# Reordering the opening of a fused pre-norm attention and ternary FFN kernel

## The diff under test

Five things move, and no arithmetic does. The first group of dummy products has 8 in place of 11. GpSimd makes both low halves of the first transposed x, then `rstd1` (before: one half, `rstd1`, the other half), and adds the bias to all four tiles of x at once, ahead of `y_lo`. VectorE centres W_q ahead of the products with rstd. With the FFN of batch 0, VectorE takes all four q(1) tiles out of PSUM and computes the second hidden tile ahead of both `k_lo`, and the hidden tile 3 ahead of the normalisation of q. TensorE puts the third up/gate tile between the first down product and the sum of k. ScalarE makes `hid_hi` of tile 3 ahead of the copies of `kxT`; in later batches its order and VectorE's stay as they were.

```diff
@@
 TERNARY_EPS = 1e-8
 ACT_SCALE = 1024.0
 HID_SCALE = 0.5
-WARM_PRODUCTS = 11
+WARM_PRODUCTS = 8
 HID_BUFS = 3
 MAGIC = 1.5 * 2.0 ** 23
 
@@
                 pool.wait_ge(s_var2, b + 1)
                 nc.gpsimd.tensor_tensor(rstd2[:], var2[:], minus_half[:], ALU.pow).then_inc(s_rstd2, 1)
 
-            def low_of_xT(b, halves=range(DH)):
-                for h in halves:
+            def low_of_xT(b):
+                for h in range(DH):
                     pool.wait_ge(s_xT_hi, b * DH + h + 1)
                     nc.gpsimd.tensor_tensor(xT_lo[:, b % 2, h], xt_raw[:, b, h], xT_hi[:, b % 2, h].bitcast(F32),
                                             ALU.subtract).then_inc(s_xT_lo, 1)
@@
                 for t in range(T):
                     nc.gpsimd.tensor_tensor(y_lo[:, t], y[:, t], y_hi[:, t].bitcast(F32), ALU.subtract).then_inc(s_y_lo, 1)
 
-            def x_and_bias(b, tiles=range(T)):
-                for t in tiles:
+            def x_and_bias(b):
+                for t in range(T):
                     nc.gpsimd.tensor_tensor(xb[:, t], rows(x_all, b)[:, t], bo_all, ALU.add).then_inc(s_xb, 1)
 
             def round_weight(n, raw):
@@
                 nc.gpsimd.tensor_tensor(hid_lo[:, i], hid[:, i], hid_hi[:, i], ALU.subtract).then_inc(s_hid_lo, 1)
 
             pool.wait_ge(filled, 1)
-            low_of_xT(0, (0,))
+            low_of_xT(0)
             rstd1_of(0)
-            low_of_xT(0, (1,))
             pool.wait_ge(wq_hi_done, 1)
             nc.gpsimd.tensor_tensor(flat(wq_lo[:]), flat(wq_c[:]), flat(wq_hi[:]).bitcast(F32), ALU.subtract).then_inc(wq_lo_done, 1)
             pool.wait_ge(bq_bo_in, 16)
             for j in range(2):
                 pool.wait_ge(x0_in[j], 16)
-            x_and_bias(0, (0, 1))
+            x_and_bias(0)
             low_of_y(0)
             round_weight(0, wu_raw)
-            x_and_bias(0, (2, 3))
             low_of_xT(1)
             round_weight(1, wg_raw)
             rstd2_of(0)
@@
                     high_of_hidden(1, b)
                 silu_of_up(2, b)
                 high_of_hidden(2, b)
-                copy_ksum(a)
-                if b:
+                if b:
+                    copy_ksum(a)
                     copy_kxT(a)
                     silu_of_up(3, b)
+                    high_of_hidden(3, b)
                 else:
                     silu_of_up(3, b)
+                    copy_ksum(a)
+                    high_of_hidden(3, b)
                     copy_kxT(a)
-                high_of_hidden(3, b)
                 silu_of_up(4, b)
                 high_of_qz(a)
                 high_of_hidden(4, b)
@@
             norm1_stats(0, range(2, 4))
             norm1_var(0)
             low_of_weight(wk_lo, wk_c, wk_hi, wk_hi_done, wk_lo_done)
+            dve.wait_ge(q_mean, 1)
+            centre(wq_c, down_ps[1][:, 0:D], q_centred)
             dve.wait_ge(bias_in, 16)
             norm1_decay(0)
-            dve.wait_ge(q_mean, 1)
-            centre(wq_c, down_ps[1][:, 0:D], q_centred)
             dve.wait_ge(bk_decayed, 1)
             for t in range(T):
                 evict_k(t, 0)
@@
             hidden(0, 0)
             evict_k(2, 1)
             evict_k(3, 1)
+            for t in range(T):
+                evict_q(t, 1)
+            hidden(1, 0)
             low_of_k(0, 1)
-            evict_q(0, 1)
-            evict_q(1, 1)
             low_of_k(1, 1)
-            hidden(1, 0)
-            evict_q(2, 1)
-            evict_q(3, 1)
             chained(nc.vector.tensor_scalar(out_scale[:], ug_scale[:], scale[:, 2:3], 1.0 / HID_SCALE, ALU.mult, ALU.mult))
 
             for b in range(LAST):
@@
                     dve.wait_ge(x_in[a], 16)
                     norm1_stats(a + 1)
                     norm1_var(a + 1)
-                normalise_q(a)
-                hidden(3, b)
+                if b:
+                    normalise_q(a)
+                    hidden(3, b)
+                else:
+                    hidden(3, b)
+                    normalise_q(a)
                 mask_kv(a)
                 if a < LAST:
                     norm1_decay(a + 1)
@@
                     up_gate(3, b)
                 else:
                     down(0, b)
+                    up_gate(3, b)
                     sum_k(a)
-                    up_gate(3, b)
                     sum_kx(a)
                 down(1, b)
                 sum_kv(a)
```

## The program it belongs to

```python
def attn(x, Wq, bq, Wk, bk, Wv, bv, Wo, bo):       # x is layernormed
    Q = relu(proj(Wq, bq)) * decay
    K = relu(proj(Wk, bk)) * decay
    V = proj(Wv, bv)
    KV = einsum('bhnd,bhne->bhde', K, V)
    Z = 1.0 / (einsum('bhnd,bhd->bhn', Q, K.sum(axis=2))[..., None] + EPS)
    out = einsum('bhnd,bhde->bhne', Q, KV) * Z
    return einsum('bnm,dm->bnd', out, Wo) + bo

def ffn(x, W_up, W_gate, W_down):                  # x is layernormed
    wu, wg, wd = ternary_quant(W_up), ternary_quant(W_gate), ternary_quant(W_down)
    hidden = silu(x @ wu.T) * (x @ wg.T)
    return hidden @ wd.T

x = x + attn(layernorm(x), ...)
x = x + ffn(layernorm(x), ...)
```

## Baseline

| what | us |
| --- | --- |
| time, median of 3 (range) | 172.77 (172.17 to 173.16) |
| the profiled execution: time, span | 172.87, 171.1 |
| TensorE (PE) busy in the span | 160.4 (94%) |
| VectorE (DVE) busy | 119.7 (70%) |
| ScalarE (ACT) busy | 94.8 (55%) |
| GpSimd (POOL) busy | 88.9 (52%) |
| load of wk_c: issued, then to landing | 0.71, 4.1 |
| load of wq_c: issued, then to landing | 1.75, 7.0 |
| first half of x transposed (to xT_hi 0): issued, then to landing | 1.23, 5.0 |
| second half (to xT_hi 1): issued, then to landing | 1.72, 5.3 |

### One profiled run, no edit

The page is one execution under the profiler, slowest core; times in us unless marked ns, Lnnn a source line. Parts: engine busy times, 40 slices in busy tenths (PEclk is TensorE's granted clock), DMA queues, the critical chain, the costliest instruction groups (busy, mean ns, idle before and its releaser), DMA issues.

```text
span 171.1 us, 2869 instructions
## 1 busy us (share of the span) xinstructions
PE 160.4 (94%) x1079; PEld 118.3 (69%) x1079; DVE 119.7 (70%) x252; ACT 94.8 (55%) x154; POOL 88.9 (52%) x102
## 2 busy tenths in 40 slices
PE   6998979999499899999999999999999999999991
PEld 2487968973377695788777686678976777556570
DVE  0477987978899777577699678487697585643263
ACT  3259878678633576664334586563325518454540
POOL 2267699787881496221943594224702851154500
PEclk9999999999999999999999999999999999999999
DMA  4999991000000000012000000030000000030003
GB/s 150 393 401 371 348 368 66 2 4 2 0 2 0 0 4 0 0 47 79 0 2 0 4 0 0 0 126 0 0 0 0 4 0 0 0 126 4 0 0 123
DMA packets 8478, 11.23 MB, mean 66 GB/s; under 512 B 400, under 2 KB 6800, under 8 KB 8464
## 3 DMA queue, kind: packets, MB, share of 16 engines
q1 hardware_dynamic: 7632, 9.97, 16.8%
q10 hardware_dynamic: 832, 1.08, 1.8%
HBM read 8.95 MB, written 2.10 MB: 65 GB/s over the span
## 4 chain that ended last, share of the span: by engine, by line
PE 75%; DVE 13%; POOL 5%; issue 3%; ACT 1%; DVEq 1%; POOLq 0%
PE up L1011 7%; PE down L1034 7%; PE gate L1018 7%; PE gate L1011 7%; PE up L1018 7%; PE down L1035 7%; PE bank_b L1060 3%; PE bank_a L974 2%; DVE q L606 2%; DVE hid L702 2%; POOL wd_raw L339 2%; PE bank_b L965 2%; DVE k_lo L612 1%; DVE qz_lo L656 1%; PE bank_a L887 1%
## 5 line engine op out<-in xcount | busy, mean ns | idle before, releaser
L346 POOL TENSOR_TENSOR hid_lo<-hid,hid_hi 128x512 f16<-128x512 f32 x27 | 32.1, 1191 | 57.6 <-ACT hid_hi L471 57.6
L702 DVE SCALAR_TENSOR_TENSOR hid<-silu,hid_scale,gate 128x512 f32<-128x512 f32 x31 | 23.1, 746 | 18.5 <-PE gate L1018 10.6
L471 ACT CAST hid_hi<-hid 128x512 f16<-128x512 f32 x31 | 19.2, 619 | 25.6 <-DVE hid L702 24.3
L1034 PE MATMUL down<-qdT,hid_hi 128*128 128x256 f16 x128 | 29.6, 273 | 2.5 <-DVE q L606 2.5
L465 ACT ACTIVATE silu<-up,up_scale 128x512 f32<-128x512 f32 x32 | 21.9, 685 | 16.8 <-PE up L1018 16.8
L1035 PE MATMUL down<-qdT,hid_lo 128*128 128x256 f16 x128 | 29.6, 272 | 0.0
L1011 PE MATMUL up<-y2T_hi,quT 128*128 128x512 f16 x64 | 19.3, 381 | 0.1
L1011 PE MATMUL gate<-y2T_hi,qgT 128*128 128x512 f16 x64 | 19.0, 379 | 0.0
L1018 PE MATMUL gate<-y2T_lo,qgT 128*128 128x512 f16 x64 | 19.0, 379 | 0.0
L1018 PE MATMUL up<-y2T_lo,quT 128*128 128x512 f16 x64 | 19.0, 379 | 0.0
L1034 PEld LDWEIGHTS down<-qdT,hid_hi 128*128 128x128 f16 x128 | 12.5, 98 | 6.4 <-issue 3.0
(11 more groups left out here) (245 smaller groups left out, 378.7 us busy)
## 6 DMA issues: line engine op xcount, KB each, us to landing
xt_raw<-in_xt_dram SPq DMA_DIRECT2D x3, 512.0 KB, 10.3
x_all<-in_x_dram SPq DMA_DIRECT2D x3, 512.0 KB, 9.7
out_dram<-x_all SPq DMA_DIRECT2D x3, 512.0 KB, 3.0
wu_raw<-in_w_up_dram SPq DMA_DIRECT2D x1, 1024.0 KB, 8.7
wg_raw<-in_w_gate_dram SPq DMA_DIRECT2D x1, 1024.0 KB, 10.7
wd_raw<-in_w_down_dram SPq DMA_DIRECT2D x1, 1024.0 KB, 13.0
x_all<-in_x_dram SPq DMA_DIRECT2D x2, 256.0 KB, 4.5
out_dram<-x_all SPq DMA_DIRECT2D x2, 256.0 KB, 2.2
```

Source lines behind the costliest of these rows:

```text
L346: nc.gpsimd.tensor_tensor(hid_lo[:, i], hid[:, i], hid_hi[:, i], ALU.subtract).then_inc(s_hid_lo, 1)
L471: nc.scalar.copy(hid_hi[:, e % HID_BUFS], hid[:, e % HID_BUFS]).then_inc(s_hid_hi, 1)
L702: nc.vector.scalar_tensor_tensor(hid[:, e % HID_BUFS], silu[:, e % 2], hid_scale[:], gate_ps[e % 2][:], ALU.mult, ALU.mult).then_inc(s_hid, 1)
L1034: mm(ps, hid_hi[:, e % HID_BUFS, tok], qdT[:, e], start=e == 0 and t % 2 == 0, stop=False, skip_group_check=True)
```

## A guess before measuring

Up to 57 us waits through VectorE, GpSimd and TensorE in turn were taken as the bound, then nearly gapless TensorE; 172.8 - 2.2 (opening) - 0.3 (FFN of batch 0) = 170.3 us, range 169.0 to 171.9.

## Timing with the edit

Change in run time: -0.52%.

The changed kernel took 171.90 us (median of 9 executions, 171.59 to 172.19); the kernel before took 173.06 us (median of 9, 172.17 to 173.16) beside it. The ratio is 0.9948, 95% interval 0.9929 to 0.9966: a gain of 0.9 us (0.6 to 1.2), or 1.16 us by the medians, where 2.5 us had been forecast. The profiled execution took 172.19 us, its span is 170.4 us.

The account below looks back on a forecast made before the run.

Parts of the forecast that it names:

- Fewer dummy products bring W_k 0.8 us forward.: Opening: eight dummy products end at about 4.8 us, so W_k's mean and high part come about 0.8 us earlier.
- W_q's centring near 10, wq_lo near 11.4, and all behind them 2.2 us earlier.: Opening: W_q's centring moves from 12.20 to 10, wq_lo from 13.62 to about 11.4; q projections and q_ksum follow, 2.2 us.
- The four additions of the bias ahead of y_lo cost 1.9 us, and y_lo still comes about 1.4 earlier.: Opening, GpSimd: four bias additions ahead of y_lo cost 1.9 us; y_lo about 1.4 us earlier, which just suffices.
- All behind q_ksum keeps the lead.: After the opening: q_ksum and all behind it up to the weight roundings follow the earlier start, put at 2.2 us.
- The new orders in the first FFN give 0.3 us, as VectorE is the limit; the folding of W_o waits for about 2.: FFN of batch 0: q(1) comes 1.9 us earlier, but fold_wo's wait grows from 0.51 to about 2; 0.3 us gained.
- VectorE's idle 0.47 us: FFN of batch 0: VectorE works without a gap from 46 to 57 us; only its idle 0.47 us can be saved.
- The strongest rival: the clock.: Opening: fewer dummies, TensorE's clock rises later, products take twice as long, y_lo is last wait; 173.8 us; chance of slower 0.04.

## Review

### Why the prediction was wrong in size

The main cause of the gain: W_k's mean no longer waits for dummy products behind its load, and TensorE's long wait in the first FFN, which let its clock fall, is gone. The kernel before with eight dummy products at the start in place of eleven, and ten others in that wait, took 171.92 us against 172.82: a gain of 0.8 us (0.5 to 1.0), where the change has 0.9 (0.6 to 1.2). The larger share seems to be that of the shorter group at the start: against the ten executions of the kernel before in which the clock didn't fall (median 172.67) the gain is still 0.75 us. The shorter group was not run without the filled wait. What the many new orders brought besides is too small for the intervals.

Point by point:

- *Fewer dummy products bring W_k 0.8 us forward.* Right: its centring went from 7.33 to 6.40. Two reservations. With eleven dummies W_k was also centred at 6.40, in the profiled execution of the kernel that has only the new orders of the first FFN. There the group took 4.20 us, not 4.87, as TensorE became fast sooner after the start. And with eight the load comes last in only three of six profiled executions (TensorE waits 0.20 to 0.48 us for it, 0.40 in the change); in three of the six the mean of W_k took 1.56 to 2.05 us in place of 1.10, and W_k was centred as late as 7.05.
- *W_q's centring near 10, wq_lo near 11.4, and all behind them 2.2 us earlier.* The first two were right (9.95 and 11.37). The inference was the step that failed, and it makes most of the error: 1.0 us was measured at q_ksum, the product that needs all of q. The products for q need a bank that the first eviction of k frees; the prediction didn't follow that eviction, and it stood at 12.77, before at 12.80. W_q's centring was no longer ahead of it, but two things held it: GpSimd's root (rstd) ended at 11.36 (before 10.81), behind both low halves; and the product behind the root, `shift`, of four columns, took 1.19 us because GpSimd's wq_lo had started 0.11 us before it. In the kernel before it had taken 1.16 us behind GpSimd's second low half of x; moving W_q ahead put wq_lo in that place. Holding wq_lo back until rstd's products were done gave `shift` in 0.16 us and the eviction at 11.58, though q_ksum only 0.55 us and the time not measurably earlier (171.53 us). In one execution with the same opening, W_k centred at 6.39 and `shift` by chance ahead of wq_lo, q_ksum came at 16.97, 0.85 of the missing 1.2 us. The Trainium skill states the rule (SBUF — State Buffer, "Who interferes with whom"): a VectorE instruction with two inputs in SBUF contends with a GpSimd instruction that reads SBUF, the shared ports are an exclusive lock, and the order of issue decides which of the two waits. The trace agrees, 1.19 against 0.16 us.
- *The four additions of the bias ahead of y_lo cost 1.9 us, and y_lo still comes about 1.4 earlier.* It started 0.47 us earlier (17.25 against 17.72), after 1.36 us of waiting for ScalarE's y_hi and not behind the additions. That cost nothing further on: the lead was 0.99 us at q_ksum and 0.98 at the first addition of attention (28.00 against 28.98).
- *All behind q_ksum keeps the lead.* Not quite: it was 0.98 us at the first addition of attention and 0.57 at the aggregation of its statistics (31.43 against 32.00). VectorE stood 0.50 us there for nothing that the profile shows. All five profiled kernels in which W_q is centred early and the four bias additions stand together do so for 0.48 to 0.50 us, the three with the old orders there don't. What causes it stays open.
- *The new orders in the first FFN give 0.3 us, as VectorE is the limit; the folding of W_o waits for about 2.* The mechanism was right: TensorE won 2.05 us of its wait ahead of the first down product and gave most of it back in waits of 1.37 and 0.63. In a pair of traces without a fall of the clock its worth was 0.07 us. Alone it took 172.18 us against 172.74, with an interval from 0.6 us of gain to none, and in executions of equal mean clock 0.0 to 0.2 us. VectorE's idle 0.47 us did go, but three instructions on it grew by 0.53 (`var`), 0.40 (`q_ksum`) and 0.55 us (`den`), each while GpSimd was in hid_lo, and `shift` shrank by 0.96.
- *The strongest rival: the clock.* It was expected at the start, where fewer dummies might let it rise later and cost 1 us. In part it did: in one execution with eight dummies the mean of W_k took 2.05 us, before 1.33. But W_k was still centred 0.40 us earlier, and no kernel got slower. The clock mattered more at 45 us. With the opening changed alone the kernel took 172.76 us against 172.74. TensorE waited 2.54 us and its granted clock fell to 0.50, 1.2 GHz, between 45 and 49 us; 10 of 12 executions had a mean clock that tells of such a fall and took 172.4 to 173.3 us, against 171.3 and 171.4 in the other two. The new orders in the FFN, worth next to nothing by their own durations, are what let the opening's lead arrive: none of the 35 executions with them, in four kernels, had such a mean clock. With the opening changed alone and the wait filled by ten dummy products, none of 6 executions had it either, and the time was 171.52 us in place of 172.76. The Trainium skill (TensorE: Matmul & The Clock Gate, "HAM oscillation — how this bites in real kernels") names idle gaps between groups of products as what drops the clock in mid-kernel. The trace agrees in part: the fall came behind a gap, but one of 2.54 us, shorter than those of the page, and the kernel before has the same gap and no such mean clock in 33 of 45 executions; the measurement decides.

By the two profiled executions the sum closes: W_k 0.93, the rest of the way to q_ksum 0.06, the idle time on VectorE and its surroundings -0.43, the FFN part 0.07, together 0.63 us, as measured where TensorE starts to fold W_o into kv (57.04 against 57.67). The medians differ by 1.16 us; single executions of one kernel differ by as much as that (171.82 to 173.41 for the kernel before), so the sum of one pair of traces doesn't fix the size, and the last digits of this split are those of these executions.

### What to carry to other kernels

An earlier operand is worth only what the next instruction can use: ask of each product also who frees its bank, and follow that chain too. Before an instruction of VectorE on the critical path, look what GpSimd starts just ahead of it; four columns can cost as much as GpSimd's whole tile. And test a part of a change together with TensorE's long waits: the new opening was worth 1.2 us or nothing, depending on whether the wait behind it was filled.

### What the runs showed of the hardware

- Behind a wait of 2.54 us, with TensorE busy before and after it, the granted clock fell to half. With practically the same wait (2.55 us) the mean clock told of a fall in only 12 of 45 executions of the kernel before, and in 10 of 12 once all ran about a microsecond earlier. Where in the kernel before it fell isn't shown, as its profiled execution had no fall; a fall went with 0.4 to 0.5 us there (medians 173.00 against 172.61, and 173.21 against 172.67), with 1.5 us once all ran earlier (172.85 against 171.35).
- TensorE became fast at different moments after the start of the same dummy group: eleven products took 4.87 us in one execution and 4.20 in another, and with that W_k's centring moved by 0.93 us. This is read from durations, 0.43 us for a product of 512 columns at first (1.2 GHz) and 0.25 later: the granted clock in the rows stands at 1.00 from the start in all eight traces.
- A VectorE product of four columns took 0.16 us, or 1.16 to 1.19 us when a GpSimd instruction on 512 columns had started 0.11 to 0.14 us before it.
